# A fused mixture-and-FFN kernel: context load in two parts, second LayerNorm regrouped, transposed hidden tile copied in two halves

## The chip, the cores and the metric

The kernel runs on one core of one Trainium2 chip. The metric is device microseconds (us) of one execution, the median over runs. The kernel before was timed three times: 99.62, 97.49 and 99.49 us, so its median is 99.49 us. A separate execution was recorded by the profiler.

## The reference, cut to what matters

1024 tokens `x` of width 256 (4 x 256), one token id each, and `ctx` of shape 4 x 256 x 256, which serves as the three weight matrices of four experts.

```python
def _layernorm(x): return (x - mean(x)) / sqrt(var(x) + 1e-5)

# block 1: the expert of a token is its id // 3125 (clipped to 0..3)
for e in range(4):
    g = silu(einsum('bsd,fd->bsf', hidden, ctx[e])); u = einsum('bsd,fd->bsf', hidden, ctx[e])
    y = einsum('bsf,df->bsd', g * u, ctx[e])
    out = where(expert_ids == e, y, out)
x = x + block1(_layernorm(x))

# block 2: three linear layers with quantised operands, HIDDEN = 1024
def bit_linear(x, w, b):
    scale_x = 127 / clip(max|x| of the row, 1e-5); x_dq = clip(round(x * scale_x), -128, 127) / scale_x
    gamma_w = clip(mean|w|, 1e-5);                 w_dq = clip(round(w / gamma_w), -1, 1) * gamma_w
    return x_dq @ w_dq.T + b
gate = silu(bit_linear(x, gate_w, gate_b)); val = bit_linear(x, val_w, val_b)
x = x + bit_linear(gate * val, out_w, out_b)        # x inside is _layernorm(x)
```

## The kernel before, in words

All order is written by hand: each engine has one program, run in order, and the engines meet only at semaphores. Tokens are sorted by expert into 8 tiles of 128 (pairs b = 0..3 of tiles 2b, 2b+1).

**Routing (to about 8 us).** VectorE and TensorE compute each token's slot, and `token_at` (L624, signal `token_made`). GpSimd gathers the 8 tiles of x by indirect DMA (`gather`, L321, signals `x_in[t]`). SyncE's queue loads everything else: gate and value weights first, then, behind a wait on `x_in[0]`, ctx in two DMAs (L291 to L293), then the biases behind `x_in[3]`, then the output weights behind `x_in[5]` (L298).

**TensorE's prelude (L995 to L1013).** It sums the absolute weights (`total_weights`), and reads 8 expert numbers and 3 edge tiles into registers. `warm` matmuls stand between the reads; they compute nothing that is used.

**Block 1.** Per pair: `stats1` on VectorE (L661), rstd by a power on GpSimd (L334), the even tile normed on VectorE (`norm1_even`, L675), the odd one on ScalarE (`norm_odd`, L461), transposed by TensorE (`transpose_h`), copied by ScalarE (`copy_ht`), multiplied with ctx (`product`), silu on ScalarE and the product on VectorE (`make_gu`), transposed and copied (`transpose_g`, `copy_gt`), projected (`project`), and added to x on VectorE (`add_y`). Four pairs and two edge entries, in the order of L1015 to L1037. Between these VectorE quantises the weights in 12 pieces of 512 columns (`quantise`, L579), and ScalarE finds their signs (`find_side`).

**Second LayerNorm.** `stats2_` (VectorE), `make_rstd2` (GpSimd), `norm2_even` (VectorE, it also makes `shift2`) and `norm2_odd` (ScalarE), `find_scale` (VectorE: row maximum, step, scale), `round_h2` (ScalarE), `coefficients` (GpSimd, L357: bias coefficients in three bf16 parts), `transpose_q` (TensorE: 4 transposes of h and 2 of the coefficients, one signal `qt_done`), `copy_qt` (ScalarE: both copies, one signal `qt_made`). All of it is once per pair.

**Block 2, per tile j.** `gate_value(j, c)` for two halves c of 512 columns (TensorE, L945), silu on ScalarE (L530), `make_hid` on VectorE (L783), maximum and scales (L797 to L815), rounding on GpSimd (L411), `transpose_hidden(j)` (L963), the copy `hid_t` on ScalarE (L537, one instruction of 1024 columns), `output(j)` (L971), `finish(j)` on VectorE (L791), and the scatter on GpSimd. TensorE's loop (L1044 to L1052) runs gate_value(j+2, 0), transpose_hidden(j), [transpose_q for j = 1, 2], gate_value(j+2, 1), output(j). The last tile has a path of its own that is split in halves already (L1054 to L1066).

**PSUM.** Eight banks; outputs use bank 6 for j < 3 and alternate 6 and 7 from then on (L262), as bank 7 holds `qt_ps` and `ct_ps` before. So output(j) waits for `finish(j-1)` while j < 3 and for `finish(j-2)` after (L976).

## Time and profile before

| | us |
|---|---|
| median of the three runs | 99.49 (97.49 to 99.62) |
| profiled execution, its own time | 97.09 |
| its span, first to last instruction | 95.3 |
| TensorE busy | 70.7 (74%) |
| VectorE busy | 68.9 (72%) |
| ScalarE busy | 53.2 (56%) |
| GpSimd busy | 45.1 (47%) |

The span is 1.8 us shorter than the profiled execution's time. Busy shares are means over stages with different limits, so they don't say by themselves which engine sets the end; the timelines of the stages do. In these, a row gives start (us), length (us), engine, line, operation, output<-input and count; "[0.88 <-ACT ht L430]" is the idle time before it and what ended it.

### The profile page before, as it was taken

Reading aid. Unit: us, or ns where it says so; the run is one execution under the profiler, and the core shown is the slowest. Engines: PE = TensorE matmul, PEld = TensorE weight load, DVE = VectorE, ACT = ScalarE, POOL = GpSimd, SP = SyncE. Lnnn points to the kernel's source line nnn. Section 1 sums busy time; section 2 is a strip of 40 time slices with the busy share of each in tenths; the row PEclk is TensorE's granted clock in tenths of the full one; section 3 lists DMA queues with packets and bytes.
Section 4 is the critical chain, followed back from the end, with each engine's and each line's share of the span. In section 5 each row is a group of like instructions: output and inputs, shape, how many; then the busy total and the mean of one; then the engine's idle time right before and its main releaser. Section 6 shows DMA issues by size and latency. Waiting matters only on the chain.

```text
span 95.3 us, 1425 instructions
## 1 busy us (share of the span) xinstructions
PE 70.7 (74%) x406; PEld 43.8 (46%) x410; DVE 68.9 (72%) x199; ACT 53.2 (56%) x82; POOL 45.1 (47%) x86
## 2 busy tenths in 40 slices
PE   0124778696989999995429880999999999994710
PEld 0112124483869998884212320525555454553600
DVE  0384795554485948887499999999667999799620
ACT  5044982445769559026464546359959547295500
POOL 7006778382020040020773766088846587762470
PEclk9999999999999999999996699759999999999999
DMA  2799499368600001000000000000010101011031
GB/s 49 199 392 363 107 194 387 77 83 275 249 7 0 0 0 7 3 0 0 0 3 3 0 7 0 0 0 0 3 55 0 60 2 55 0 55 55 0 110 55
DMA packets 3599, 6.81 MB, mean 71 GB/s; under 512 B 1672, under 2 KB 2056, under 8 KB 3592
## 3 DMA queue, kind: packets, MB, share of 16 engines
q1 hardware_dynamic: 2680, 4.53, 16.1%
q0 software_dynamic: 768, 2.10, 6.8%
q10 hardware_dynamic: 144, 0.10, 0.4%
q8 instruction: 3, 0.05, 0.2%
q14 instruction: 4, 0.03, 0.1%
HBM read 5.65 MB, written 1.05 MB: 70 GB/s over the span
## 4 chain that ended last, share of the span: by engine, by line
PE 45%; DVE 22%; issue 14%; ACT 9%; POOL 2%; DMA 2%; POOLq 1%; SPq 0%; DVEq 0%; ACTq 0%
PE bank L877 8%; PE bank L955 7%; PE bank L979 7%; PE bank L855 6%; PE bank L909 4%; ACT hid_t L537 4%; DVE hid L788 3%; PE bank L885 3%; PE bank L959 3%; DVE hid_max L798 3%; DVE x_sb L747 2%; DMA consts_sb<-table 2%; PE bank L865 2%; DVE stats L667 2%; PE bank L968 2%
## 5 line engine op out<-in xcount | busy, mean ns | idle before, releaser
L955 PE MATMUL bank<-w_q,qt 128*128 128x512 bf16 x60 | 17.3, 413 | 4.4 <-DVE hid L788 2.9
L530 ACT ACTIVATE gate_act<-bank,deq 128x512 f32<-128x512 f32 x16 | 11.0, 688 | 12.6 <-PE bank L959 11.3
L336 POOL TENSOR_TENSOR rstd<-var_eps,minus_half 128x2 f32<-128x2 f32 x8 | 6.0, 749 | 19.4 <-DVE var_eps L673 19.3
L788 DVE SCALAR_TENSOR_TENSOR hid<-bank,deq,gate_act 128x512 f32<-128x512 f32 x16 | 11.7, 745 | 2.5 <-ACT gate_act L530 2.5
L411 POOL TENSOR_SCALAR hid<-hid,scale_h 128x1024 f32<-128x1024 f32 x7 | 8.0, 1149 | 9.2 <-DVE scale_h L803 9.2
L322 POOL DMA_INDIRECT x_sb<-x,token_at x8 | 8.1, 1018 | 7.0 <-DVE token_at L624 5.1
L877 PE MATMUL bank<-ctx_sb,ht 128*128 x32 | 9.6, 451 | 1.7 <-ACT ht L430 1.7
L955 PEld LDWEIGHTS bank<-w_q,qt 128*128 128x128 bf16 x64 | 5.8, 103 | 9.8 <-DVE hid L788 3.4
L329 POOL DMA_INDIRECT out<-result,token_at x8 | 8.0, 999 | 4.3 <-DVE result L794 3.5
L798 DVE TENSOR_REDUCE hid_max<-hid 128x1 f32<-128x1024 f32 (+1 forms) x8 | 9.2, 1153 | 0.3
L582 DVE SCALAR_TENSOR_TENSOR w_q<-w_sb,neg_half,side 128x512 bf16<-128x512 f32 x12 | 8.6, 745 | 0.4 <-ACT side L458 0.4
L909 PE MATMUL bank<-ctx_sb,gt 128*128 x32 | 7.8, 387 | 1.3 <-ACT gt L446 1.3
L979 PE MATMUL bank<-w_q,hid_t 128*128 128x256 bf16 x56 | 7.4, 276 | 1.8 <-ACT hid_t L537 1.3
L877 PEld LDWEIGHTS bank<-ctx_sb,ht 128*128 128x128 f32 x32 | 6.9, 225 | 3.5 <-issue 2.4
L537 ACT ACTIVATE hid_t<-bank,unlift 128x1024 bf16<-128x1024 f16 x7 | 7.8, 1108 | 1.2 <-PE bank L968 1.2
L452 ACT ACTIVATE w_abs<-w_sb 128x1024 bf16<-128x1024 f32 x6 | 6.3, 1050 | 3.7 <-DMA w_sb<-gate_t 3.6
L458 ACT ACTIVATE side<-w_sb,half 128x1024 bf16<-128x1024 f32 x6 | 6.7, 1142 | 2.0 <-DVE inv_gamma L577 2.0
L667 DVE BATCH_NORM_STATS2 stats<-x_sb 128x6 f32<-128x256 f32 x16 | 6.1, 415 | 2.3 <-DMA x_sb<-x,token_at 2.3
L440 ACT ACTIVATE gu<-bank 128x512 f32<-128x512 f32 (+1 forms) x6 | 3.4, 561 | 7.3 <-PE bank L877 5.5
L855 PE MATMUL bank<-pairs_sb 128*128 128x384 f16 x13 | 6.3, 498 | 1.5 <-issue 1.4
L464 ACT ACTIVATE h<-x_sb,shift,rstd 128x256 f32<-128x256 f32 x8 | 4.6, 593 | 4.7 <-DVE shift L677 4.7
L979 PEld LDWEIGHTS bank<-w_q,hid_t 128*128 128x128 bf16 x56 | 5.0, 98 | 4.2 <-issue 3.0
(116 smaller groups left out, 132.1 us busy)
## 6 DMA issues: line engine op xcount, KB each, us to landing
w_sb<-gate_t SPq DMA_DIRECT2D x2, 512.0 KB, 4.6
w_sb<-val_t SPq DMA_DIRECT2D x2, 512.0 KB, 6.1
ctx_sb<-ctx_t SPq DMA_DIRECT2D x2, 512.0 KB, 5.1
w_sb<-out_t SPq DMA_DIRECT2D x2, 512.0 KB, 5.8
eyes_sb<-eyes SPq DMA_DIRECT2D x1, 128.0 KB, 4.9
x_sb<-x,token_at POOLq DMA_INDIRECT x8, 5.1
out_b_sb<-out_b SPq DMA_DIRECT2D x1, 128.0 KB, 4.1
out<-result,token_at POOLq DMA_INDIRECT x8, 2.6
```

What stands on the lines that cost most here:

```text
L322: pool.indirect_dma_start(out=x_sb[:, t, :], out_offset=None, in_=x[:, :], in_offset=bass.IndirectOffsetOnAxis(ap=token_at[:, t:t + 1], ax ...
L530: act.activation(gate_act[:, j % 2, c * 512:(c + 1) * 512], gv_ps[2 * c], ACT.Silu, scale=deq[:, j, 0:1]).then_inc(gate_made, 1)
L537: act.activation(hid_t[:, m % 2, :, :], hidt_ps[m % 2], ACT.Identity, bias=unlift[:, :]).then_inc(hidt_made, 1)
L582: dve.scalar_tensor_tensor(w_q[:, i, part], w_sb[:, i, part], neg_half[:, i:i + 1], side[:, i, part], ALU.is_lt, ALU.min).then_inc(w_q_mad ...
L667: dve.bn_stats(st[:, t, :], x_sb[:, t, :]).then_inc(chain, 1)
L788: dve.scalar_tensor_tensor(hid[:, j % 2, part], gv_ps[2 * c + 1], deq[:, j, 1:2], gate_act[:, j % 2, part], ALU.mult, ALU.mult).then_inc(h ...
L798: dve.tensor_reduce(to, hid[:, j % 2, part], AXIS_X, ALU.max, apply_absolute_value=True).then_inc(done, 1)
L855: pe.matmul(p_ps[0][:, 0:3 * P], ones16, pairs_sb[:, :], start=True, stop=True)
L877: last = pe.matmul(p_ps[n % 2][:, j * F:(j + 1) * F], ht[:, k, t, :], ctx_sb[:, expert[t], k, :], start=(k == 0), stop=(k == KD - 1))
L909: last = pe.matmul(y_ps[m % 2][:, s, :], gt[:, of % 2, (fb * 2 + s) * P:(fb * 2 + s + 1) * P], ctx_sb[:, expert[2 * of + s], fb, :], start ...
L955: pe.matmul(gv_ps[2 * c + i], qt[:, j, k, :], gate_val[i][:, k, c * 512:(c + 1) * 512], start=(k == 0), stop=False)
L979: last = pe.matmul(o_ps(j), hid_t[:, j % 2, k, :], w_out[:, k, :], start=(k == 0), stop=(k == KH - 1))
```

## The change

The context DMAs get separate waits: the first on `token_made`, the second on `x_in[0]`. Gather 4 moves behind the first rstd. TensorE's prelude reads experts before the first `total_weights`, and `warm` matmuls are added behind transpose_h(0) and transpose_h(1). VectorE's order changes: quantisation of the value weights moves ahead of add_y(0), three of the four output pieces ahead of add_y(2), and the stats and scales of pairs 2 and 3 into the hidden loop, one pair at a time. For these two pairs GpSimd makes `shift2` and ScalarE norms both tiles. `copy_qt` signals its two copies apart, and `ct_ps` moves to bank 0. transpose_q(2) and (3) move behind output(1) and output(3), and outputs stay in bank 6 until j = 5. The copy of each transposed hidden tile becomes two instructions of 512 columns with a signal each, and `output` waits for each half.

```diff
-        ct_ps = bank[7][:, 256:384].bitcast(BF16).rearrange("p (j t) -> p j t", j=2)
+        ct_ps = bank[0][:, 0:P].bitcast(BF16).rearrange("p (j t) -> p j t", j=2)
...
-            return o_banks[j % 2 if j >= 3 else 0]
+            return o_banks[j % 2 if j >= 5 else 0]
...
-            sp.wait_ge(x_in[0], 16)
             for i in range(2):
+                sp.wait_ge((token_made, x_in[0])[i], (1, 16)[i])
                 sp.dma_start(ctx_sb[:, 2 * i:2 * i + 2, :, :], ctx_t[:, 2 * i:2 * i + 2, :, :]).then_inc(ctx_in[i], 16)
...
+            def make_shift2(b):
+                pool.wait_ge(rstd2_made, b + 1)
+                for t in range(2 * b, 2 * b + 2):
+                    last = pool.tensor_scalar(shift2[:, t:t + 1], mean_var2[:, t, 0:1], rstd2[:, t:t + 1], -1.0,
+                                              ALU.mult, ALU.mult)
+                last.then_inc(shift2_made, 1)
...
-            for t in range(5):
+            for t in range(4):
                 gather(t)
             pool.wait_ge(made, 5)
             make_rstd(0, var_eps, rstd, var_ready, rstd_made)
+            gather(4)
             gather(5)
...
             make_rstd2(0)
-            make_rstd2(1)
             pool.wait_ge(gamma_made, 6)
             pool.wait_ge(made, 10)
             coefficients(0)
+            make_rstd2(1)
             coefficients(1)
-            make_rstd2(2)
-            make_rstd2(3)
...
+                if j == 0:
+                    make_rstd2(2)
+                    make_shift2(2)
                 if j == 1:
                     coefficients(2)
+                    make_rstd2(3)
+                    make_shift2(3)
+                if j == 2:
                     coefficients(3)
...
+            def norm2_both(b):
+                norm(2 * b, rstd2, shift2, shift2_made, h2_even_made)
+                norm2_odd(b)
...
             def copy_qt(b):
                 act.wait_ge(qt_done, b + 1)
                 act.activation(qt[...], qt_ps[...], ACT.Identity,
+                               bias=unlift[:, :]).then_inc(qt_made, 1)
+                act.wait_ge(ct_done, b + 1)
+                act.activation(flat(coef_t[:, pair(b), :]), flat(ct_ps), ACT.Copy).then_inc(ct_made, 1)
...
-                        act.activation(hid_t[:, m % 2, :, :], hidt_ps[m % 2], ACT.Identity,
-                                       bias=unlift[:, :]).then_inc(hidt_made, 1)
-                        if j in (3, 4):
-                            copy_qt(j - 1)
+                        for i in range(2):
+                            part = slice(i * KH // 2, (i + 1) * KH // 2)
+                            act.activation(hid_t[:, m % 2, part, :], hidt_ps[m % 2][:, part, :], ACT.Identity,
+                                           bias=unlift[:, :]).then_inc(hidt_made, 1)
...
                 if j == 1:
-                    norm2_odd(2)
-                    norm2_odd(3)
+                    norm2_both(2)
                 if j == 2:
-                    for t in range(4, TILES):
-                        round_h2(t)
+                    round_h2(4)
+                    round_h2(5)
+                    norm2_both(3)
+                if j == 3:
+                    copy_qt(2)
+                    round_h2(6)
+                    round_h2(7)
+                if j == 5:
+                    copy_qt(3)
```

VectorE's program, whole where it changes (unchanged lines without a mark):

```diff
             quantise(0, 1)
+            stats1(0)
             quantise(0, 2)
-            stats1(0)
+            norm1_even(0)
+            make_gamma(1)
+            stats1(1)
             quantise(0, 3)
-            norm1_even(0)
-            stats1(1)
-            make_gamma(1)
             norm1_even(1)
+            quantise(1, 0)
+            make_gu(0)
             stats1(2)
-            make_gu(0)
+            quantise(1, 1)
             norm1_even(2)
-            quantise(1, 0)
+            quantise(1, 2)
+            make_gu(1)
             stats1(3)
-            make_gu(1)
+            quantise(1, 3)
             norm1_even(3)
-            quantise(1, 1)
...
             add_y(0)
-            quantise(1, 2)
-            quantise(1, 3)
...
             make_gu(4)
+            quantise(2, 0)
             add_y(1)
-            quantise(2, 0)
             quantise(2, 1)
+            quantise(2, 2)
             add_y(2)
...
             stats2_(1)
+            add_y(4)
             norm2_even(1)
             find_scale(1)
-            add_y(4)
-            quantise(2, 2)
+            add_y(5)
             quantise(2, 3)
-            add_y(5)
-            stats2_(2)
-            stats2_(3)
...
                 if j == 0:
-                    norm2_even(2)
-                    norm2_even(3)
+                    stats2_(2)
                 if j == 1:
                     find_scale(2)
+                    stats2_(3)
+                if j == 2:
                     find_scale(3)
```

TensorE:

```diff
             def transpose_q(b):
...
+                        last = pe.transpose(qt_ps[:, j, k, :], h2_16[:, 2 * b + j, k * P:(k + 1) * P, 0], eye16)
+                last.then_inc(qt_done, 1)
                 pe.wait_ge(coef_made, b + 1)
                 for j in range(2):
                     last = pe.transpose(ct_ps[:, j, :], coef[:, 2 * b + j, :], eye_bf)
-                last.then_inc(qt_done, 1)
+                last.then_inc(ct_done, 1)
...
             def output(j):
...
-                    pe.wait_ge(result_made, j if j < 3 else j - 1)
-                pe.wait_ge(hidt_made, j + 1)
+                    pe.wait_ge(result_made, j if j < 5 else j - 1)
                 for k in range(KH):
+                    if k % (KH // 2) == 0:
+                        pe.wait_ge(hidt_made, 2 * j + k // (KH // 2) + 1)
...
-            total_weights(0)
...
             for t in range(TILES):
                 warm(1)
+                load_expert(t)
+                if t == 1:
+                    total_weights(0)
+            for i in range(2):
+                warm(1)
+                load_edge(i)
             total_weights(1)
+            warm(2)
             pe.wait_ge(eyes_in, 16)
             transpose_h(0)
+            warm(1, 1)
+            load_edge(2)
             pe.wait_ge(ctx_in[0], 16)
             pe.wait_ge(ctx_in[1], 16)
             product(0)
             transpose_h(1)
+            warm(2, 1)
             product(1)
...
                 transpose_hidden(j)
-                if j in (1, 2):
-                    transpose_q(1 + j)
                 if j + 2 < TILES:
                     gate_value(j + 2, 1)
                 output(j)
+                if j in (1, 3):
+                    transpose_q((j + 3) // 2)
```

gate_value waits for `ct_made` (and, for j = 0, `bias_placed`) only ahead of its two bias matmuls; the waits of transpose_hidden and of the last tile's transposes on `hidt_made` count two signals a tile.

## Rows read from the trace of the kernel before

**Rows 1.** Busy time by stretch; the clock column is TensorE's granted clock.

```profile
core 0: us, PE busy (x) PEld busy (x) DVE busy (x) ACT busy (x) POOL busy (x), PEclk, DMA share, GB/s
...
46.00:54.00 8.00, 4.85 (x24) 1.74 (x23) 6.94 (x22) 3.91 (x7) 5.19 (x17) 0.79 0.01 2
54.00:60.00 6.00, 3.13 (x16) 1.03 (x16) 5.90 (x12) 3.31 (x6) 3.76 (x5) 0.99 0.01 3
60.00:70.00 10.00, 9.91 (x63) 4.99 (x63) 8.25 (x20) 7.45 (x12) 7.03 (x19) 0.83 0.00 1
```

**Rows 2.** TensorE's timeline at the start: start, length, what, idle before.

```profile
8.82 1.00 PE L855 MATMUL bank<-pairs_sb 128*128 128x384 f16 x2
...
16.43 1.06 PE L865 MATMUL bank<-eyes_sb,h 128*128 128x128 f32 x4
...
18.38 3.78 PE L877 MATMUL bank<-ctx_sb,ht 128*128 x8 [0.88 <-ACT ht L430]
...
23.78 1.99 PE L877 MATMUL bank<-ctx_sb,ht 128*128 x8 [0.77 <-ACT ht L430]
```

**Rows 3.** VectorE, GpSimd and ScalarE timelines, first norms.

```profile
7.62 0.17 DVE L564 TENSOR_REDUCE edge_tile<-past 128x3 int32<-128x21 f32 x1
...
14.40 1.09 POOL L336 TENSOR_TENSOR rstd<-var_eps,minus_half 128x2 f32<-128x2 f32 x1 [0.42 <-DVE var_eps L673]
...
25.99 0.76 DVE L667 BATCH_NORM_STATS2 stats<-x_sb 128x6 f32<-128x256 f32 x2 [1.42 <-DMA x_sb<-x,token_at]
...
28.16 0.60 ACT L464 ACTIVATE h<-x_sb,shift,rstd 128x256 f32<-128x256 f32 x1 [0.78 <-DVE shift L677]
```

**Rows 4.** VectorE, GpSimd and ScalarE timelines, 37 to 49 us.

```profile
37.44 1.41 DVE L582 SCALAR_TENSOR_TENSOR w_q<-w_sb,neg_half,side 128x512 bf16<-128x512 f32 x2
...
44.48 0.17 DVE L705 RECIPROCAL scale_x<-step_x 128x2 f32<-128x2 f32 x1
...
46.43 0.22 POOL L371 CAST coef<-scale_x 128x24 bf16<-128x24 f32 x1
...
47.81 0.22 POOL L383 CAST coef<-scale_r 128x8 bf16<-128x8 f32 x1
...
48.41 0.69 ACT L480 ACTIVATE qt<-bank,unlift 128x512 bf16<-128x512 f16 x1 [1.10 <-PE bank L939]
```

**Rows 5.** TensorE and VectorE timelines, first hidden tiles.

```profile
49.73 0.81 PE L955 MATMUL bank<-w_q,qt 128*128 128x512 bf16 x3 [1.36 <-ACT coef_t L482]
...
53.47 1.40 DVE L788 SCALAR_TENSOR_TENSOR hid<-bank,deq,gate_act 128x512 f32<-128x512 f32 x2
...
56.93 1.02 DVE L677 SCALAR_TENSOR_TENSOR shift<-mean_var,rstd 128x2 f32<-128x2 f32 x1
...
58.75 1.40 DVE L788 SCALAR_TENSOR_TENSOR hid<-bank,deq,gate_act 128x512 f32<-128x512 f32 x2
...
61.62 1.91 PE L955 MATMUL bank<-w_q,qt 128*128 128x512 bf16 x4
```

**Rows 6.** TensorE and ScalarE timelines, the loop and its end.

```profile
69.36 1.03 PE L955 MATMUL bank<-w_q,qt 128*128 128x512 bf16 x4
...
76.86 1.03 PE L979 MATMUL bank<-w_q,hid_t 128*128 128x256 bf16 x8
...
77.73 1.03 PE L955 MATMUL bank<-w_q,qt 128*128 128x512 bf16 x4
...
79.70 1.11 ACT L537 ACTIVATE hid_t<-bank,unlift 128x1024 bf16<-128x1024 f16 x1
...
80.95 1.03 PE L979 MATMUL bank<-w_q,hid_t 128*128 128x256 bf16 x8
...
87.83 1.03 PE L979 MATMUL bank<-w_q,hid_t 128*128 128x256 bf16 x8 [1.30 <-ACT hid_t L537]
```

**Rows 7.** Groups by line and shape: xcount, busy, mean ns, idle before.

```profile
L537 ACT ACTIVATE hid_t<-bank,unlift 128x1024 bf16<-128x1024 f16 x7 | 7.8, 1108 | 1.2 <-PE bank L968 1.2
...
L554 ACT ACTIVATE hid_t<-bank,unlift 128x512 bf16<-128x512 f16 x1 | 0.7, 687 | 0.4 <-PE bank L1059 0.4
```

More of the change, by code:

```diff
@@ L232, in build @@
         qt_made = sem("qt_made")
+        ct_done = sem("ct_done")
+        ct_made = sem("ct_made")
         gv_done = sem("gv_done")
@@ L459, in find_side, with norm @@
                                bias=half[:, i:i + 1]).then_inc(side_made, 1)
-            def norm_odd(b, rs, sh, ready, done):
-                act.wait_ge(ready, b + 1)
-                t = 2 * b + 1
+            def norm(t, rs, sh, ready, done):
+                act.wait_ge(ready, t // 2 + 1)
                 act.activation(h[:, t, :], x_sb[:, t, :], ACT.Identity, scale=rs[:, t:t + 1],
@@ L467, in norm1_odd @@
             def norm1_odd(b):
-                norm_odd(b, rstd, shift, shift_made, h_odd_made)
+                norm(2 * b + 1, rstd, shift, shift_made, h_odd_made)
             def norm2_odd(b):
-                norm_odd(b, rstd2, shift2, shift2_made, h2_odd_made)
+                norm(2 * b + 1, rstd2, shift2, shift2_made, h2_odd_made)
+            def norm2_both(b):
+                norm(2 * b, rstd2, shift2, shift2_made, h2_even_made)
+                norm2_odd(b)
             def round_h2(t):
@@ L480, in copy_qt @@
                 act.activation(qt[:, pair(b), :, :].rearrange("p j k t -> p (j k t)"),
-                               qt_ps.rearrange("p j k t -> p (j k t)"), ACT.Identity, bias=unlift[:, :])
-                act.activation(flat(coef_t[:, pair(b), :]), flat(ct_ps), ACT.Copy).then_inc(qt_made, 1)
+                               qt_ps.rearrange("p j k t -> p (j k t)"), ACT.Identity,
+                               bias=unlift[:, :]).then_inc(qt_made, 1)
+                act.wait_ge(ct_done, b + 1)
+                act.activation(flat(coef_t[:, pair(b), :]), flat(ct_ps), ACT.Copy).then_inc(ct_made, 1)
             sum_weights(0, 0)
@@ L851, in _, with warm @@
         def _(pe):
-            def warm(count):
+            def warm(count, i=0):
                 for _ in range(count):
-                    pe.matmul(p_ps[0][:, 0:3 * P], ones16, pairs_sb[:, :], start=True, stop=True)
+                    pe.matmul(p_ps[i][:, 0:3 * P], ones16, pairs_sb[:, :], start=True, stop=True)
             def transpose_h(b):
@@ L932, in transpose_q @@
                     pe.wait_ge(qt_made, b)
+                    pe.wait_ge(ct_made, b)
                 pe.wait_ge(h2_rounded, 2 * b + 2)
@@ L935, in transpose_q @@
                     for k in range(KD):
-                        pe.transpose(qt_ps[:, j, k, :], h2_16[:, 2 * b + j, k * P:(k + 1) * P, 0], eye16)
+                        last = pe.transpose(qt_ps[:, j, k, :], h2_16[:, 2 * b + j, k * P:(k + 1) * P, 0], eye16)
+                last.then_inc(qt_done, 1)
                 pe.wait_ge(coef_made, b + 1)
@@ L948, in gate_value @@
                     pe.wait_ge(w_q_made, 8)
-                    pe.wait_ge(bias_placed, 16 * 6)
                 else:
@@ L956, in gate_value @@
                                   start=(k == 0), stop=False)
+                pe.wait_ge(ct_made, j // 2 + 1)
+                if j == 0:
+                    pe.wait_ge(bias_placed, 16 * 6)
                 for i in range(2):
@@ L964, in transpose_hidden @@
                 if j >= 2:
-                    pe.wait_ge(hidt_made, j - 1)
+                    pe.wait_ge(hidt_made, 2 * (j - 1))
                 pe.wait_ge(hid_rounded, j + 1)
@@ L999, in _, with load_expert, load_edge @@
             pe.wait_ge(made, 6)
-            total_weights(0)
             pe.wait_ge(expert_made, 2)
             expert = []
+            edge = []
+            def load_expert(t):
+                expert.append(pe.value_load(expert_of[0:1, t:t + 1], min_val=0, max_val=E - 1))
+            def load_edge(i):
+                edge.append(pe.value_load(edge_tile[0:1, i:i + 1], min_val=0, max_val=TILES - 1))
             for t in range(TILES):
                 warm(1)
-                expert.append(pe.value_load(expert_of[0:1, t:t + 1], min_val=0, max_val=E - 1))
-            warm(1)
-            total_weights(1)
-            edge = []
-            for i in range(E - 1):
-                warm(1)
-                edge.append(pe.value_load(edge_tile[0:1, i:i + 1], min_val=0, max_val=TILES - 1))
-            warm(1)
+                load_expert(t)
[4 more added lines that the diff above has]
+                load_edge(i)
+            total_weights(1)
+            warm(2)
             pe.wait_ge(eyes_in, 16)
             transpose_h(0)
+            warm(1, 1)
+            load_edge(2)
             pe.wait_ge(ctx_in[0], 16)
@@ L1052, in _ @@
                 output(j)
+                if j in (1, 3):
+                    transpose_q((j + 3) // 2)
             for c in range(2):
                 pe.wait_ge(last_rounded[c], 1)
-                pe.wait_ge(hidt_made, TILES - 2)
+                pe.wait_ge(hidt_made, 2 * (TILES - 2))
                 pe.wait_ge(hid_made, CH * TILES)
```

## The prediction, made before the changed kernel was run

> **What bounds the kernel now.** I read the busy time by stretch first, then the timelines of the four engines from start to end, and asked at each joint what ended the wait.
>
> To 8 us it is routing, which the change leaves alone. From 8.8 us TensorE runs 13 fillers with register reads between [rows 2], and is free for the first transposes only at 16.4, where h of pair 0 has just come from the rstd at 14.4 [rows 2, 3]. The granted clock is shown as full here, but the durations contradict it: eight product matmuls take 3.78 us at 18.38 and 1.99 us at 23.78 [rows 2]. I read the first as 1.2 GHz and the second as 2.4 GHz; the rise lies between them, in the pause after the first long stretch of dense matmuls. At 26 us tiles 6 and 7 of x arrive late: VectorE waits 1.42 us for them, and their h is there only at 28.8 [rows 3]. From then TensorE is dense to about 39 us.
>
> From 48 to 68 us VectorE is the bound: 5.90 of 6.00 us busy between 54 and 60 [rows 1]. Its first hidden tile starts at 53.47, though TensorE began that tile's matmuls at 49.73; its second starts at 58.75 [rows 5]. From about 70 us TensorE is the bound: output(3) at 76.86, output(4) at 80.95, a period of 4.1 us, made of gate_value 1.2, transposes 0.5, the copy of `hid_t` 1.11 with hand-overs of 0.25 (the other gate_value half runs beside it), and output 1.03 [rows 6].
>
> **The change, part by part,** against the profiled execution (span 95.3, time 97.09).
>
> *Start.* The experts' numbers are ready at 7.79, and TensorE used to wait for the weight sums until 8.4; now its fillers start at about 7.9 instead of 8.82 [rows 2, 3]. The first weight sum moves behind two fillers, so gamma comes some 0.65 late, and with it ScalarE's signs and the first quantised pieces. But one piece of 0.70 (1.41 for two [rows 4]) moves behind stats1(0), so stats1(0) starts where it did. With gather 4 out of the way and rstd perhaps 0.7 rather than 1.09 [rows 3], h(0) comes between 0 and 0.4 earlier, and the transposes start near 15.9: product(0) gains 0.5 (bounds 0 and 0.8). The fillers behind transpose_h(0) and (1) stand in pauses of 0.88 and 0.77 [rows 2] and cost nothing; without that cover three cost 0.33 each at the low clock. ctx part 1 leaves 3 us earlier into a queue still moving value weights; it may delay x[0] and x[1] by some tenths, hidden by the quantising ahead of stats1(0).
>
> *Clock and tiles 6, 7.* With the pauses filled, I expect the rise up to one product sooner, worth up to 1.9 us of the 3.78. But TensorE then runs into h(3): ready at 28.76, used at 29.2, so without earlier x only 0.45 can be kept. Gathers 6 and 7 go out some 0.4 earlier, and the output weights, which wait for x[5], later, as gathers 4 and 5 move behind the rstd; I take 0.7 earlier for x[7] (bounds 0 and 1.2). Together, start and clock gain g = 0.7 at the dense stretch (bounds 0 and 1.1).
>
> *37 to 50 us.* A third output piece, 0.70, goes ahead of add_y(2); the value pieces fit into earlier waits. The second LayerNorm starts 0.5 later, less g. coefficients(0) stood behind rstd2(1): it began at 46.43, although scale_x was there at 44.65, and took 1.6 us [rows 4]. It now starts at 45.25. But ScalarE's copy of qt stands behind norm2_odd(1) in its queue, which waits for the rstd2(1) now behind the coefficients; so the copy still starts at 48.4 [rows 4] and gate_value(0,0) at 49.4 instead of 49.73. Little comes of this step.
>
> *VectorE's block ahead of the loop.* Two stats (1.15 each) and one piece (0.70) leave the stretch ahead of tile 0; the bound becomes the silu of gate_value(0,0), behind the rounding of tiles 2 and 3. The first hidden product starts at 51.4, not 53.47; its second half waits for gate_value(0,1) until 52.65. Scales of tile 0 are done at 55.05 instead of 56.6. Then stats2(2), 1.15, where two norms with shifts took 2.2, stretched to 1.02 for one tiny shift beside GpSimd's rounding [rows 5]. Tile 1 starts at 56.2 instead of 58.75: 2.5 gained. find_scale(2), stats2(3), tile 2 follow, to 64.55.
>
> *The new waits.* norm2_both(3) on ScalarE needs GpSimd's round(1), coefficients(2) (1.6), rstd2(3) (0.7) and two shifts: 63.5. Queued behind it are silu(3,0), hid_t(1) and silu(3,1); VectorE and TensorE wait for these, silu(3,0) by 1.1 us. On TensorE, transpose_q(2) now directly precedes gate_value(4,0), which needs its copy: 0.25 of transposes, 0.69 of copy [rows 4] and hand-overs, in which TensorE stands idle some 0.8. gate_value(4,0) starts at 68.1, not 69.36 [rows 6]: 1.25 is left of 2.5. Before out(3) the gap is 1.9 (74.95 for 76.86), as the old order paid pauses and the second transpose_q there. The same stall after output(3) then takes 1.1: gate_value(6,0) at 77.1 against 77.73 [rows 6]. output(3) and (4) also wait for one finish more; by this walk finish(2) ends at 74.85, 0.1 ahead of output(3), so this costs nothing, and 0.5 if VectorE is that much later.
>
> *The split copy.* In the loop the other gate_value half covers all but 0.14 of the copy, which is what three tiles gain each. For output(6), which starts at 87.83 after 1.30 idle [rows 6], it is worth 0.5, but the last transposes then wait for VectorE's scale. One copy of 1024 columns lasts 1.11, one of 512 0.69 [rows 7]: two one behind the other cost between 0.1 (if the starts overlap as in other chains on ScalarE) and 0.27; I take 0.15, and it delays each silu behind it, so VectorE's last tiles gain 0.5, and output(7) 0.9.
>
> The row for 512 columns against that for 1024 leaves 0.27 of fixed time in each copy. The Trainium skill (ScalarE: Activation LUTs, Rules for kernel authors) speaks against the split: it budgets about 0.3 us per ACTIVATE besides the elements. By that, seven splits add 2.1 us to ScalarE, 0.15 more per tile than I take, and as the silus of the last three tiles stand behind a copy, the sum would be some 0.4 worse; ScalarE's load of 53 us leaves room for the rest.
>
> *Low clock later.* The clock column is 0.79 over 8 us and 0.83 over 10 us [rows 1], each worth 3.4 us at the low level. Before the first, TensorE had been nearly idle from 46 to 49.7; before the second, from 57 to 59.5. A gate_value half of four matmuls then takes 1.91 instead of 1.03 [rows 5, 6]. Both stood beside VectorE work and cost little. Now gate_value(0,1) and (2,0) are on the path, and the pauses (46.9 to 49.4, 55 to 57) are barely shorter. Bounds: 0, and 1.7 for each of the two; I take 0.8 in all.
>
> **Sum.** 95.3 - 0.9 - 0.7 (g) + 0.8 = 94.5 span; plus the 1.8 around it: 96.3 us.
>
> **Against the median.** The profiled 97.09 lies near the lowest run; the median is 2.4 higher. No trace shows those runs. What would make 2 us: a clock rise one product later (1.99 becomes 3.8), which the fillers should prevent. So I let 96.3 stand as median, and expect the new kernel to vary less. Compared with 99.49 that is 3.2% faster, with a fast execution 0.8%. About 2% is what a measurement of this kernel can tell from no change.
>
> **Rivals.**
> - *Start-up and clock eat it.* x[6], x[7] land no earlier (g = 0) and both low stretches lie on the path in full, or some executions still rise late: 97.09 - 0.9 + 1.7 = 97.9, to 99.3. For it: TensorE's pauses remain. Against it: the fillers.
> - *More than I count.* The waits for qt are partly hidden, as silus are done early, and the clock stays up: 95.3 - 0.9 - 1.1 - 0.8 + 1.8 = 94.3. For it: VectorE loses 2.2 us and its whole block ahead of tile 0. Against it: the queue orders above.
> - *Slower.* ScalarE's queue is blocked by norm2_both(3). GpSimd's chain for pair 3 is 4.4 us long and begins at tile 1's scale; rows of GpSimd beside VectorE's work are stretched (rstd 1.09). Each us there delays silu(3,0), hid_t(1) and all behind them. It passes the profiled time if the chain is 0.8 longer, and the median if 3.2 longer; doubled, it gives 100.7. Against it: most of its rows are short, 0.22 for a cast [rows 4].
>
> **Chances.** Forecast (95.3 to 97.4) 0.50, more gain 0.15, start-up and clock 0.22, slower 0.13. Faster by over 2% of the median: 0.47 + 0.15 = 0.62. Within 2%: the clock case 0.22, the forecast's edge 0.03, half of the blocked queue 0.05: 0.30. Slower 0.08. The range 94.4 to 99.0 leaves out the blocked queue's upper part and the tails of the two others.
>
> **What would show it.** First transposes near 15.9 and product(0) well under 3.78 us; stats1(3) before 25.5; first hidden product at 51.4 - g; ScalarE idle ahead of the norms of tiles 6 and 7; TensorE idle 0.8 before gate_value(4,0) and (6,0); a loop period of 3.95 for tiles 4 to 6. Wrong if x[7] lands later, if VectorE waits for silu more than 1 us per tile in tiles 0 to 3, or if the clock falls inside the loop.

## The result

The changed kernel is slower. Its median is 100.69 us (99.58 to 102.36, 4 runs) against 98.63 us of the kernel before (97.49 to 99.62, 4 runs); the ratio is 1.0287 with a 95% interval of 1.0174 to 1.04. In a second measurement, on another occasion and beside the experiments, it was 1.0205 (1.0145 to 1.0265). Both intervals lie above 1 and both reach below 1.02, so slower is shown, and slower by more than 2% is not. Ratios are made from undisturbed executions, so they can differ a little from the ratio of the medians. I had forecast 96.3 us and given "slower" a chance of 0.08.

The profiled execution took 100.7 us with a span of 98.9 us, 3.6 more than before, where I had expected 0.8 less. Two rows of the kernel before, the transposes of pair 3 and the second LayerNorm's first statistics:

```profile
29.21 0.60 PE L865 MATMUL bank<-eyes_sb,h 128*128 128x128 f32 x4
...
40.61 0.75 DVE L667 BATCH_NORM_STATS2 stats<-x_sb 128x6 f32<-128x256 f32 x2
```

TensorE's timeline of the changed kernel (start, length, engine, line, what, count, idle before), with the row of VectorE's same statistics among them:

```profile
18.30 3.78 PE L901 MATMUL bank<-ctx_sb,ht 128*128 x8 [0.56 <-ACT ht L444]
...
23.71 2.28 PE L901 MATMUL bank<-ctx_sb,ht 128*128 x8
...
30.74 0.65 PE L889 MATMUL bank<-eyes_sb,h 128*128 128x128 f32 x4 [0.70 <-DVE h L705]
...
43.30 0.75 DVE L692 BATCH_NORM_STATS2 stats<-x_sb 128x6 f32<-128x256 f32 x2
...
51.27 1.55 PE L981 MATMUL bank<-w_q,qt 128*128 128x512 bf16 x4 [1.85 <-ACT qt L497]
...
53.29 1.88 PE L981 MATMUL bank<-w_q,qt 128*128 128x512 bf16 x4
...
70.24 1.05 PE L1009 MATMUL bank<-w_q,hid_t 128*128 128x256 bf16 x8 [1.08 <-DVE result L817]
...
72.38 1.02 PE L981 MATMUL bank<-w_q,qt 128*128 128x512 bf16 x4 [0.76 <-ACT qt L497]
...
81.44 1.02 PE L981 MATMUL bank<-w_q,qt 128*128 128x512 bf16 x4 [0.76 <-ACT qt L497]
...
90.72 1.10 PE L1009 MATMUL bank<-w_q,hid_t 128*128 128x256 bf16 x8 [0.87 <-ACT hid_t L558]
```

These are product(0), product(1), the transposes of pair 3, the statistics, gate_value(0,0) and (0,1), output(1), gate_value(4,0), gate_value(6,0) and output(6). Against [rows 2, 5, 6] and the two rows of the kernel before above, the reader sees four stages:
- The two products stand where they stood, 18.30 for 18.38 and 23.71 for 23.78, and the first still takes 3.78 us. The fillers brought nothing here, and product(1) takes 2.28 where it took 1.99: the clock rose within it, not ahead of it.
- The transposes of pair 3 start at 30.74; before it was 29.21. The second LayerNorm's first statistics start at 43.30; before, 40.61. So 1.5 us are lost at the first point and 2.7 at the second. Of the 1.2 between, 0.6 is the piece now ahead of add_y(1). The other 0.6 lies between these transposes and project(1), 6.0 us for 5.4, though TensorE's work there is the same: so it is in all six traces with the new order of VectorE, but also in two of the eight with the old one. Its cause stays open.
- gate_value(0,0) starts 1.5 later than before, the hidden products only 0.65 later (54.12, below): 2.0 us are given back between the statistics and that point.
- gate_value(4,0) is 3.0 later than before, (6,0) 3.7: the waits of 0.76 behind transpose_q, which the kernel before did not have, and the 1.08 ahead of output(1).

VectorE's first hidden products, and the clock from 46 to 54 us (the column behind the five engines), of the changed kernel:

```profile
54.12 0.75 DVE L811 SCALAR_TENSOR_TENSOR hid<-bank,deq,gate_act 128x512 f32<-128x512 f32 x1 [0.92 <-ACT gate_act L549]
...
56.26 0.75 DVE L811 SCALAR_TENSOR_TENSOR hid<-bank,deq,gate_act 128x512 f32<-128x512 f32 x1 [1.38 <-ACT gate_act L549]
...
59.80 1.39 DVE L811 SCALAR_TENSOR_TENSOR hid<-bank,deq,gate_act 128x512 f32<-128x512 f32 x2
```

```profile
46.00:54.00 8.00, 5.24 (x22) 2.55 (x23) 5.80 (x18) 4.85 (x10) 4.11 (x16) 0.85 0.00 1
```

The second half of tile 0 waits 1.38 us for its silu, since gate_value(0,1) at 53.29 ran at the low clock: 1.88 us for four matmuls, where 1.03 is the length at the high one. Tile 1 starts at 59.80; before, at 58.75 [rows 5].

### The profile page after: what moved, and what is told of

It reads as the page before. It is cut to its first block, busy times and chain, and to the rows that moved or that the text cites. A ratio compares the mean times of both kernels' runs of the same rounds, so it can differ in the third digit from the quotient of the medians.

```text
span 98.9 us, 1443 instructions
## 1 busy us (share of the span) xinstructions
PE 74.0 (75%) x412; PEld 43.6 (44%) x412; DVE 67.4 (68%) x195; ACT 55.1 (56%) x91; POOL 46.3 (47%) x90
## 4 chain that ended last, share of the span: by engine, by line
PE 38%; DVE 31%; ACT 10%; POOL 7%; issue 7%; DMA 2%; POOLq 1%; DVEq 1%; SPq 0%; ACTq 0%
PE bank L981 11%; PE bank L901 6%; POOL rstd L338 5%; DVE hid_max L821 4%; DVE hid L811 4%; DVE stats L692 3%; PE bank L988 3%; PE bank L1009 3%; PE bank L909 3%; DVE w_q L607 2%; PE bank L997 2%; ACT gate_act L549 2%; ACT qt L497 2%; DMA consts_sb<-table 2%; PE bank L933 2%
## 5 line engine op out<-in xcount | busy, mean ns | idle before, releaser
L981 PE MATMUL bank<-w_q,qt 128*128 128x512 bf16 x64 | 18.7, 420 | 5.5 <-ACT qt L497 3.4
L811 DVE SCALAR_TENSOR_TENSOR hid<-bank,deq,gate_act 128x512 f32<-128x512 f32 x16 | 11.7, 746 | 6.0 <-ACT gate_act L549 6.0
L338 POOL TENSOR_TENSOR rstd<-var_eps,minus_half 128x2 f32<-128x2 f32 x8 | 7.0, 871 | 16.7 <-DVE var_eps L698 16.5
L477 ACT ACTIVATE h<-x_sb,shift,rstd 128x256 f32<-128x256 f32 x10 | 5.8, 597 | 10.5 <-DVE shift L702 7.9
L558 ACT ACTIVATE hid_t<-bank,unlift 128x512 bf16<-128x512 f16 x14 | 8.8, 683 | 0.7 <-PE bank L997 0.7
L879 PE MATMUL bank<-pairs_sb 128*128 128x384 f16 x15 | 7.0, 505 | 2.2 <-issue 1.3
L933 PEld LDWEIGHTS bank<-ctx_sb,gt 128*128 128x128 f32 x32 | 5.8, 190 | 2.6 <-issue 1.2
```

What stands on the lines that cost most here:

```text
L338: pool.tensor_tensor(to[:, pair(b)], variance[:, pair(b)], minus_half[:, :], ALU.pow).then_inc(done, 1)
L558: act.activation(hid_t[:, m % 2, part, :], hidt_ps[m % 2][:, part, :], ACT.Identity, bias=unlift[:, :]).then_inc(hidt_made, 1)
L811: dve.scalar_tensor_tensor(hid[:, j % 2, part], gv_ps[2 * c + 1], deq[:, j, 1:2], gate_act[:, j % 2, part], ALU.mult, ALU.mult).then_inc(h ...
L933: last = pe.matmul(y_ps[m % 2][:, s, :], gt[:, of % 2, (fb * 2 + s) * P:(fb * 2 + s + 1) * P], ctx_sb[:, expert[2 * of + s], fb, :], start ...
L981: pe.matmul(gv_ps[2 * c + i], qt[:, j, k, :], gate_val[i][:, k, c * 512:(c + 1) * 512], start=(k == 0), stop=False)
```

## Why the start is late: a chain through four queues

The chain of waits of the changed kernel between 22 and 31 us (start, length, what):

```profile
22.12 0.61 ACT gu L454
...
22.75 0.69 DVE gu L710
23.44 0.66 DVE stats L692 x2
...
24.61 1.16 POOL rstd L338
...
25.99 0.60 ACT h L477
26.59 0.49 ACT gu L454
...
27.11 0.69 DVE gu L710
27.79 0.66 DVE stats L692 x2
...
28.96 1.13 POOL rstd L338
...
30.74 0.65 PE bank L889 x4
```

It leads from silu(0) through make_gu(0), then stats1(2), rstd(2), the shift, ScalarE's norm of tile 5, silu(1), make_gu(1), stats1(3), rstd(3) and the norm, to the transposes of pair 3. TensorE has no link in it between product(0) and those transposes. In the kernel before, stats1(2) stood ahead of make_gu(0) and ran at 19.3, while TensorE was busy with product(0):

```profile
19.31 0.75 DVE L667 BATCH_NORM_STATS2 stats<-x_sb 128x6 f32<-128x256 f32 x2
```

stats1(3) stood ahead of make_gu(1) and started when x[6] had landed, at 25.99 [rows 3]. Now stats1(2) waits for product(0), though x[5] landed at 20.8 (before, at 19.2); silu(1) stands on ScalarE behind the norm of tile 5 and starts 0.7 after product(1) could have released it; and stats1(3) starts at 27.7, 2.3 us after x[7] landed at 25.4. My prediction had looked at the landing of x[7] as the limit there and had not walked the queue ahead of it. The landing itself is not steady: in a second trace of the same kernel x[7] landed at 26.3, as before the change.

The length of the rstd in this chain is part of it: 1.16 and 1.13 us. GpSimd's power takes this long where a quantising instruction runs beside it:

```profile
24.43 0.74 DVE L607 SCALAR_TENSOR_TENSOR w_q<-w_sb,neg_half,side 128x512 bf16<-128x512 f32 x1
...
24.61 1.15 POOL L338 TENSOR_TENSOR rstd<-var_eps,minus_half 128x2 f32<-128x2 f32 x1 [3.19 <-DVE var_eps L698]
...
44.62 0.69 POOL L338 TENSOR_TENSOR rstd<-var_eps,minus_half 128x2 f32<-128x2 f32 x1 [7.67 <-DVE var_eps L698]
```

With no quantising beside it, the third row, it takes 0.69; `make_gu` ran beside it, with one input in SBUF and one in PSUM. The new order puts one piece directly behind each stats1. The Trainium skill (GPSIMD Engine Reference, Specifications) states that GpSimd's SBUF interfaces are shared with VectorE and contended by instructions that have two SBUF inputs; `quantise` reads `w_sb` and `side`, so the rows agree, at 0.4 us for each.

## The experiments

**VectorE's start order put back** in the changed kernel.

```diff
             quantise(0, 1)
-            stats1(0)
             quantise(0, 2)
+            stats1(0)
+            quantise(0, 3)
             norm1_even(0)
-            make_gamma(1)
             stats1(1)
-            quantise(0, 3)
+            make_gamma(1)
             norm1_even(1)
-            quantise(1, 0)
-            make_gu(0)
             stats1(2)
-            quantise(1, 1)
+            make_gu(0)
             norm1_even(2)
-            quantise(1, 2)
-            make_gu(1)
+            quantise(1, 0)
             stats1(3)
-            quantise(1, 3)
+            make_gu(1)
             norm1_even(3)
+            quantise(1, 1)
...
             add_y(0)
+            quantise(1, 2)
+            quantise(1, 3)
```

> The changed kernel, with VectorE's order in block 1 put back as before (stats of pair 2 ahead of the first make_gu, stats of pair 3 ahead of the second, quantisation of the value weights as before). Theory Q (queue order: stats1(2) stands behind make_gu(0), which waits for product(0), so h of pairs 2 and 3 comes late; transposes of pair 3 at 30.7 instead of 29.2 us and stats2(0) at 43.3 instead of 40.6): 1.5 to 2.2 us faster than the changed kernel, transposes of pair 3 back near 29. Rival S (the start is late by gathers, ctx load or TensorE's new prelude): within 0.4 us of the changed kernel, transposes of pair 3 still near 30.7. Rival W (late waits alone cost the time): under 0.5 us gained at the end although the start is earlier.

Measured: 98.49 us, ratio 1.0058 (1.0012 to 1.0105): 1.4 to 2.2 us less than the changed kernel, by its two ratios. Its stats1(3), transposes of pair 3 and gate_value(4,0):

```profile
25.06 0.42 DVE L692 BATCH_NORM_STATS2 stats<-x_sb 128x6 f32<-128x256 f32 x1
...
29.98 0.60 PE L889 MATMUL bank<-eyes_sb,h 128*128 128x128 f32 x4
...
69.45 1.02 PE L981 MATMUL bank<-w_q,qt 128*128 128x512 bf16 x4 [0.76 <-ACT qt L497]
```

Here product(0) began at 18.95, 0.65 later than the changed kernel's, yet the transposes come 0.8 sooner, at 29.98. Theory Q holds; S and W fall. The old order has a price of its own beside the new prelude: gamma and the pieces behind it come later, and two of these stand ahead of stats1(0) again, which starts at 13.90 where it was at 13.08 before; product(0) is late with it. But the third row, gate_value(4,0), still waits behind transpose_q, and it stands at 69.45 for 69.36 before [rows 6]: nothing is left of the lead of 1.9 us that tile 1's hidden product has in this kernel (56.86 against 58.75 [rows 5]).

**The same order alone, in the kernel before.** The edit is the reverse of the one above.

> The kernel before with only VectorE's new order in block 1 (stats1(2) behind make_gu(0), stats1(3) behind make_gu(1), value pieces ahead of add_y(0)). Theory Q: transposes of pair 3 near 30.7 instead of 29.2, 1.2 to 2.2 us slower than before. Rival (the loss needs the later x[5] or the other changes of the start as well): under 0.5 us slower.

Measured: 99.43 us, ratio 1.0169 (1.0122 to 1.0216): 1.7 us slower. The order costs this by itself; no other edit of the start is needed. Its trace is of a longer execution, 101.12 us, and TensorE's rows show why:

```profile
23.79 3.78 PE L877 MATMUL bank<-ctx_sb,ht 128*128 x8 [0.77 <-ACT ht L430]
```

Here product(1) ran at the low clock from start to end (1.99 us is its length at the high one), and the transposes of pair 3 began at 31.9, later than expected. This is the rise one product later that the prediction named for the kernel's longer executions; the five others took 99.1 to 100.1 us.

**One line of it:** stats1(2) ahead of the first make_gu, in the changed kernel.

```diff
             quantise(1, 0)
+            stats1(2)
             make_gu(0)
-            stats1(2)
             quantise(1, 1)
```

> The changed kernel with one line moved: stats1(2) ahead of the first make_gu. Theory Q by the chain of waits of the changed kernel (silu(1) stands on ScalarE behind the odd norm of pair 2, so make_gu(1), stats1(3) and the transposes of pair 3 wait for it): the odd norm of pair 2 near 24.5 instead of 26.0, silu(1) straight behind product(1), make_gu(1) 0.7 earlier, transposes of pair 3 near 30.0 instead of 30.7: 0.5 to 0.9 us faster than the changed kernel; the rest of the 2 us belongs to stats1(3) behind make_gu(1) and to the pieces. Rival (stats1(2) is the whole cause): 1.5 to 2.2 us faster. Rival (x[5] lands too late for it to matter): no change.

Measured: 99.27 us, ratio 1.0082 (1.005 to 1.0114). That is 1.2 us less than the changed kernel's second ratio and 2.0 less than its first: more than theory Q gives, and the second figure lies within the rival's range. But this ratio rests on five executions of ten, four of which had a mean granted clock of 0.99, as only two of the changed kernel's had. At this clock they took 98.1 to 98.7 us, against 99.0 and 99.6: 0.9 less on average; the same sum gives 1.4 for the whole old order (97.6 and 98.2). So the line is worth some 0.9 of 1.4 us and is not the whole cause, by few executions. The trace shows the mechanism:

```profile
20.51 0.42 DVE L692 BATCH_NORM_STATS2 stats<-x_sb 128x6 f32<-128x256 f32 x1
...
26.20 0.60 ACT L454 ACTIVATE gu<-bank 128x512 f32<-128x512 f32 x1 [0.64 <-PE bank L901]
...
27.43 0.75 DVE L692 BATCH_NORM_STATS2 stats<-x_sb 128x6 f32<-128x256 f32 x2
...
30.47 0.66 PE L889 MATMUL bank<-eyes_sb,h 128*128 128x128 f32 x4 [0.70 <-DVE h L705]
```

The statistics run at 20.5, in TensorE's product(0); the norm of tile 5 is done before silu(1), which is now released by its product. From product(0), at 18.77 here, to the transposes of pair 3 it is 11.7 us instead of 12.4, so 0.7 is gained at this point, as expected. stats1(3) still stands behind make_gu(1), at 27.43. The traced execution itself took 100.3 us.

**transpose_q(2) and (3) back in the gap,** with the banks of before. The qt copy waits for both sets of transposes, as they share bank 7 again. (A first form without this wait has no time: in it ScalarE could read bank 7 while TensorE wrote it.)

```diff
-        ct_ps = bank[0][:, 0:P] ...
+        ct_ps = bank[7][:, 256:384] ...
...
-            return o_banks[j % 2 if j >= 5 else 0]
+            return o_banks[j % 2 if j >= 3 else 0]
...
             def copy_qt(b):
                 act.wait_ge(qt_done, b + 1)
+                act.wait_ge(ct_done, b + 1)
...
-                act.wait_ge(ct_done, b + 1)
...
+                        if j in (3, 4):
+                            copy_qt(j - 1)
...
-                    copy_qt(2)
...
-                if j == 5:
-                    copy_qt(3)
...
-                    pe.wait_ge(result_made, j if j < 5 else j - 1)
+                    pe.wait_ge(result_made, j if j < 3 else j - 1)
...
                 transpose_hidden(j)
+                if j in (1, 2):
+                    transpose_q(1 + j)
                 if j + 2 < TILES:
                     gate_value(j + 2, 1)
                 output(j)
-                if j in (1, 3):
-                    transpose_q((j + 3) // 2)
```

> The changed kernel with only transpose_q(2), (3), their copies and the banks put back. Theory W (TensorE stands idle 0.76 us twice for the qt copy, and the transposes themselves stand in its way): 1.2 to 2.4 us faster than the changed kernel, so near the kernel before (ratio 1.005 to 1.018). Rival (the start alone decides): under 0.5 us gained.

Measured: 97.15 us, ratio 0.996 (0.9916 to 1.0004), 2.4 us less than the changed kernel measured beside it. Its trace (of an execution of 98.59 us) pairs well with the changed kernel's, since gate_value(3,0) starts within 0.1 us in both (65.95 and 66.06) and so does output(1) (70.18 and 70.24):

```profile
71.06 1.03 PE L980 MATMUL bank<-w_q,qt 128*128 128x512 bf16 x4
...
78.31 1.05 PE L1008 MATMUL bank<-w_q,hid_t 128*128 128x256 bf16 x8
...
79.36 1.04 PE L980 MATMUL bank<-w_q,qt 128*128 128x512 bf16 x4
```

gate_value(4,0) is 1.3 us earlier, output(3) 1.0, gate_value(6,0) 2.1, and the last scatter as much. Each placement behind an output costs TensorE the transposes, the hand-over and the copy, in which it has nothing to do; in the gap the second gate_value half stands beside the copy. The banks and the waits for `finish` were put back with it, but in the changed kernel's trace outputs 3 and 4 started without a wait, so these are not where the time went.

**Both parts put back.**

> The changed kernel with two things put back: VectorE's order in block 1, and transpose_q(2), (3) inside the loop's gap with the banks of before (copy of qt behind both transposes, as both share a bank again). Theory (the regrouped LN2 itself gains 2 us at tile 1, which the TensorE waits behind transpose_q take back): 1.3 to 2.5 us faster than the kernel before, ratio 0.975 to 0.987. Rival (VectorE's work is only moved, the loop's later half would lose the gain anyway, at output(1) or the silus): within 0.5 us of the kernel before.

Measured: 96.08 us, ratio 0.9824 (0.9768 to 0.988). This is 1.7 us less than the kernel before. It still holds the start's other edits and the split copy. The start gave none of the gain: in this trace the transposes of pair 3 stand at 29.50 for 29.21 and the second LayerNorm at 41.48 for 40.61, yet tile 1's hidden product at 57.84 for 58.75. With the copy in one piece, below, 1.3 us are left. So the regrouping of the second LayerNorm does gain, an estimated 1.3 to 1.7 us, once the two edits that hide it are gone; it was not run alone. The two add up: 1.4 (measured on another occasion) and 2.4 us alone, 3.7 together, against the ratio of 1.0205. One new wait remains in this kernel (gate_value(3,0) and output(1)):

```profile
64.44 1.04 PE L980 MATMUL bank<-w_q,qt 128*128 128x512 bf16 x4 [1.60 <-DVE hid L810]
...
68.61 1.05 PE L1008 MATMUL bank<-w_q,hid_t 128*128 128x256 bf16 x8 [0.74 <-DVE result L816]
```

output(1) waits 0.74 us for result(0), which VectorE makes only behind find_scale(3).

**finish(0) ahead of find_scale(3),** on top of that.

```diff
-                if j == 2:
-                    find_scale(3)
                 if j >= 2:
                     dve.wait_ge(deq_out_made, j - 1)
                     finish(j - 2)
+                if j == 2:
+                    find_scale(3)
```

> As the kernel with both parts put back (VectorE's start order, transpose_q in the gap), and finish(0) ahead of find_scale(3). In that kernel output(1) waited 0.74 us for result(0), which stood behind find_scale(3). Theory: output(1) and all behind it 0.5 to 0.8 us earlier, ratio to before 0.972 to 0.98. Rival: find_scale(3) later delays transpose_q(3) or the silu of tile 3 by as much, no change (0.982).

Measured: 95.78 us, ratio 0.9776 (0.9707 to 0.9844). It points the way that was expected, by 0.5 us, but the intervals of the two overlap, so the size is not settled. The wait itself is gone: output(1) comes 4.2 us behind the first half of tile 3's gate_value before the edit (64.44 to 68.61) and 3.3 after it (64.31 to 67.58).

**Fillers in TensorE's pauses** ahead of gate_value(0,0) and (2,0).

```diff
             transpose_q(0)
+            warm(10)
             gate_value(0, 0)
...
             gate_value(1, 1)
+            for _ in range(10):
+                pe.matmul(bank[0][:, 0:3 * P], ones16, pairs_sb[:, :], start=True, stop=True)
```

> As the kernel with both parts put back, with 10 unused matmuls of 384 columns in each of TensorE's two long pauses (ahead of gate_value(0,0) and of gate_value(2,0)). Theory (the low granted clock from 50 us on costs the silus of tiles 0 and 1 about 1 us on the path, and my prediction's 0.8 is right): no low stretch between 45 and 70 us, 0.5 to 1.2 us faster, ratio 0.97 to 0.977. Rival (beside VectorE's work the low clock costs nothing, or the fillers delay what follows): 0.982 or slower.

> Both of the last two at once: finish(0) ahead of find_scale(3), and the fillers in both pauses. If both terms are real and add: ratio to before 0.96 to 0.972. If both meet the same bound (VectorE in tiles 0 to 2): no better than the better of the two.

Measured: 95.59 us, ratio 0.9775 (0.9712 to 0.9838) for the fillers alone; 95.57 us, ratio 0.976 (0.9702 to 0.9819) with finish(0) first. The two traced executions with finish(0) first, without and with fillers, show what the clock does. Without, then with:

```profile
46.00:54.00 8.00, 5.80 (x31) 2.78 (x31) 5.66 (x17) 4.64 (x9) 5.28 (x17) 0.85 0.01 2
```

```profile
54.28 0.75 DVE L810 SCALAR_TENSOR_TENSOR hid<-bank,deq,gate_act 128x512 f32<-128x512 f32 x1 [1.27 <-ACT gate_act L549]
```

```profile
46.00:54.00 8.00, 7.42 (x46) 3.69 (x45) 6.20 (x18) 5.57 (x11) 5.29 (x17) 1.00 0.01 4
```

```profile
53.36 0.75 DVE L810 SCALAR_TENSOR_TENSOR hid<-bank,deq,gate_act 128x512 f32<-128x512 f32 x1 [0.44 <-ACT gate_act L549]
```

With fillers the granted clock stays full (1.00 for 0.85), and the second half of tile 0's hidden product starts 0.9 us sooner; the spans are 94.6 and 93.7. In the times less is seen: 0.2 us against finish(0) first alone, 0.5 against both parts put back, each within the intervals. The other traces offer a reason. The fall comes at different times: in two traces without fillers (VectorE's start order put back; both parts back with one copy) it came only near 59 us, and the second half of tile 0's hidden product followed the first by 1.2 us, not by 2.0 as in the trace above; one trace (the changed kernel with one copy, below) had no fall from 24 to 94 us. So 0.9 us is what the low clock costs where it meets gate_value(0,1), and it does not meet it each time; how often was not measured. The two edits do not add: I can't tell the last kernel from either of its parts.

**The split copy alone.** First in the kernel before:

> The kernel before with nothing changed but the copy of the transposed hid in two instructions with a signal each. My prediction's term: 0.14 us for each of three tiles in the loop, up to 0.5 for output(6), less 0.15 a tile for the silus behind: 0.4 to 0.9 us faster than before. Rival (the copy's second fixed cost sits ahead of each silu): 0.3 us slower to no change.

Measured: 98.01 us, ratio 0.9999 (0.9943 to 1.0054). The 0.4 to 0.9 us that I had expected are not there; the interval leaves room for 0.55 at most. Then taken out of the changed kernel (one `activation` over both halves, one signal a tile, and the waits counted accordingly):

> The changed kernel with each tile's transposed hid copied in one instruction, one signal, as before. Theory (the split is worth what the trace shows: period of the loop 3.9 instead of 4.1, output(6) starts 0.3 to 0.5 after the end of its transposes sooner): 0.4 to 1.0 us slower than the changed kernel. Rival (the split costs ScalarE more than it gives, 0.15 a tile ahead of each silu): 0.3 to 1 us faster.

Measured: 99.95 us, ratio 1.0239 (1.0171 to 1.0307), inside the changed kernel's two ratios, so the 0.4 to 1.0 us slower are not there either. And taken out of the kernel with both parts put back:

> As the kernel with both parts put back, but the transposed hid copied in one instruction: the split alone, where TensorE bounds the loop. Theory (period of the loop 4.1 instead of 3.9 to 4.08, output(6) later): 0.4 to 1.0 us slower than with the split, ratio to before 0.986 to 0.992. Rival (the split gives nothing): 0.982 as with it.

Measured: 96.68 us, ratio 0.9872 (0.9816 to 0.9928), against 0.9824 with the split; 0.5 us, and the intervals overlap. TensorE's outputs 3, 4, 6 and 7 and, second in each, gate_value(6,0), without and then with the split (the second is the kernel with finish(0) first):

```profile
75.57 1.03 PE L1005 MATMUL bank<-w_q,hid_t 128*128 128x256 bf16 x8
76.44 1.03 PE L978 MATMUL bank<-w_q,qt 128*128 128x512 bf16 x4
...
79.66 1.03 PE L1005 MATMUL bank<-w_q,hid_t 128*128 128x256 bf16 x8
...
86.54 1.03 PE L1005 MATMUL bank<-w_q,hid_t 128*128 128x256 bf16 x8 [1.30 <-ACT hid_t L556]
...
88.66 1.03 PE L1100 MATMUL bank<-w_q,hid_t 128*128 128x256 bf16 x8 [0.65 <-ACT hid_t L576]
```

```profile
76.33 1.05 PE L1008 MATMUL bank<-w_q,hid_t 128*128 128x256 bf16 x8
77.22 1.04 PE L980 MATMUL bank<-w_q,qt 128*128 128x512 bf16 x4
...
80.25 1.05 PE L1008 MATMUL bank<-w_q,hid_t 128*128 128x256 bf16 x8
...
86.51 1.10 PE L1008 MATMUL bank<-w_q,hid_t 128*128 128x256 bf16 x8 [0.87 <-ACT hid_t L558]
87.96 0.72 PE L1097 MATMUL bank<-eyes_sb,hid 128*128 128x128 f16 x8 [0.35 <-DVE hid L863]
89.23 1.03 PE L1103 MATMUL bank<-w_q,hid_t 128*128 128x256 bf16 x8 [0.55 <-ACT hid_t L578]
```

The period is 4.1 us without and 3.9 with it, and output(6) waits 1.30 and 0.87 us. So the split does what its term said, 0.2 a tile and 0.4 at output(6). But little of it reaches the end: the last transposes then wait 0.35 us for VectorE's rounding of the last tile, and output(7) follows output(6) by 2.72 us, not 2.12. From gate_value(6,0) to output(7) it is 12.22 us in each of the four traces with one copy and 12.0 in the eight with two whose rows are complete. The split is worth 0.2 us there, which the times can't tell from nothing. The headline of the change is not what made it slower.

**The changed kernel again,** as the partner of these:

> The changed kernel unaltered, to compare with on the same chip: ratio 1.02 to 1.035 to before by every theory.

Measured: 100.09 us, ratio 1.0205 (1.0145 to 1.0265).

## The prediction, step by step

*Start: wrong.* I counted the change of VectorE's order at nothing ("the value pieces fit into earlier waits") and let the prelude, the landing of x[7] and the clock set the pace: 0.7 gained at the dense stretch. Measured: the transposes of pair 3 at 30.74 for 29.21, 1.5 lost, and project(1) at 36.74 for 34.64, 2.1 lost; with the piece that went ahead of add_y(1), the second LayerNorm starts 2.7 later, where I had 0.2 earlier. The prelude's 0.5 came as 0.1: gamma was later as I had said, but the rstd took 1.09 again and not 0.7, as a quantising piece runs beside it. The clock did not rise a product sooner. x[7] landed 0.9 earlier, for the 0.7 that I took, and no one used it; in the second trace it landed no earlier, so its agreement here is luck. The order alone, in the kernel before, costs 1.7 us. This step makes 2.9 of the 4.4 us that I missed.

*37 to 50 us: right in its sizes.* The third output piece cost 0.6; I had said 0.5. gate_value(0,0) made up 1.15 from there; I had 0.8.

*VectorE's block: right in kind.* From the second LayerNorm's start on, the first hidden product made up 2.0, for 2.6 expected. The two statistics and the piece did leave the stretch.

*Low clock: under-sized in this execution.* I took 0.8 in all. The wait for the second silu of tile 0 is 1.38 here; a pair of traces gives 0.9 where the fall meets gate_value(0,1). The times with and without fillers differ by 0.2 and 0.5, so as a mean 0.8 was rather too much.

*New waits: the first sized well, one missed.* TensorE's stall behind transpose_q was 0.76, twice, for 0.8. With the transposes in front of it I had 1.1 for the second placement; the trace pair gives 1.3 for the first and 0.8 more for the second. ScalarE's blocked queue, my rival on the slower side, exists but costs nothing here: it is idle 0.32 before the norms of tiles 6 and 7, and silu(3,0) comes 0.8 late, at 68.19, but VectorE takes it only at 70.10. Missed: output(1) waits 1.08 us for result(0), now behind find_scale(3). I had checked this wait for output(3) and (4) only.

*Split copy: right in size.* Two copies take 1.26 for 1.11 [rows 7], the 0.15 that I took. Of the 0.9 at output(7), 0.63 was gate_value(6,0)'s lead and the rest, 0.27, the copy's; the traces give 0.2. What I expected of the split alone afterwards, 0.4 to 0.9, was too much: it took output(6)'s gain for the end's. The rule that I weighed from the Trainium skill (ScalarE: Activation LUTs, Rules for kernel authors), 0.3 us for each ACTIVATE, describes one copy's length, 0.69 for half the elements; in a row of copies the next starts 0.1 before the last has ended, and the trace is nearer to 0.15.

*The slower rival* had the wrong mechanism. What the sum lacked most was an instruction in VectorE's queue standing behind another that waits for the slowest product of the kernel; the cost of transpose_q behind the outputs it did contain.

*The sum, by how far each point lay behind its forecast:* 2.9 at the second LayerNorm; 0.5 more at the first hidden product; 0.9 more at tile 1, of which 0.8 was allowed for the low clock; 0.7 more at gate_value(4,0), between which and tile 1 the wait of output(1) stands; 0.2 more at the end. Together 4.4: 94.5 becomes 98.9.

## What to carry to other kernels

When a queue's order changes, walk every moved instruction to the one that now stands ahead of it, and ask what that one waits for: here 0.75 us of statistics, put behind a wait for a product at the low clock, cost more than all that the start's edits saved. A producer whose copy must be back before the next matmul belongs beside independent matmuls, not behind the last of them. And a change of many parts has to be taken apart: here the regrouping is worth some 1.3 to 1.7 us and the best version, with transpose_q in the gap, the old start, finish(0) first and fillers, 2.4% (ratio 0.976; its last two edits not told apart), while the whole came out slower.

## What the runs showed of the hardware

- The profile's clock column says full speed before the first rise (1.00 from 16 to 24 us in the changed kernel), while matmuls run at half: product(0) takes 3.78 us in the changed kernel, as before, and 1.99 is its length at the high clock. Read the lengths there, not the column. Fillers that filled most of the pauses ahead of it did not bring the rise ahead of product(0) in either trace of it; in the second it came within it (3.49 us), and product(1) began at 23.1 instead of 23.7, while the transposes of pair 3 gained only 0.3 of that.
- Twenty short fillers kept the granted clock full between 46 and 60 us in both traced executions that had them; without them it fell at least once between 50 and 66 us in eleven of the twelve other traces.
- GpSimd's power on 128x2 elements takes 0.7 us with nothing or `make_gu` beside it (0.69 at 44.62) and 1.1 beside a VectorE instruction that reads two SBUF tensors (1.15 at 24.61). VectorE's instruction for the step of pair 2, 128x2, took 0.51 us beside GpSimd's rounding of tile 1 in the changed kernel, where that for pair 0 took 0.17.
